# Cross keys stored once and copied at staging, wide sums in own attention, and context casts on GpSimd

**Trace summary.** The page is one execution under the profiler, slowest core; times in us unless marked ns, Lnnn a source line. Parts: engine busy times, 40 slices in busy tenths (PEclk is TensorE's granted clock), DMA queues, the critical chain, the costliest instruction groups (busy, mean ns, idle before and its releaser), DMA issues.

```text
span 356.6 us, 9180 instructions
## 1 busy us (share of the span) xinstructions
PE 326.9 (92%) x3631; PEld 170.0 (48%) x3631; DVE 199.3 (56%) x507; ACT 225.6 (63%) x344; POOL 8.3 (2%) x25
## 2 busy tenths in 40 slices
PE   7989999749999999999998799988999999999994
PEld 7445554424333333333343768973544444444432
DVE  7899999893432243224334767178654355344423
ACT  3679999996999999999999267042122222212211
POOL 3500000000000000000000000000000000000000
PEclk9999999978999999999999999699999999999999
DMA  7711210000000000000000899999799998983210
GB/s 249 259 61 61 65 54 0 2 0 2 2 3 3 2 0 2 2 2 2 2 2 2 317 356 384 347 373 334 220 378 369 363 340 272 374 271 119 62 62 31
DMA packets 19080, 51.23 MB, mean 144 GB/s; under 512 B 1457, under 2 KB 5729, under 8 KB 19041
## 3 DMA queue, kind: packets, MB, share of 16 engines
q1 hardware_dynamic: 14624, 37.71, 31.2%
q10 hardware_dynamic: 4416, 12.98, 10.3%
HBM read 68.26 MB, written 0.26 MB: 192 GB/s over the span
## 4 chain that ended last, share of the span: by engine, by line
PE 42%; ACT 32%; DVE 20%; issue 2%; DMA 2%; SPq 1%; ACTq 0%; DVEq 0%
ACT arena L1034 29%; PE proj L821 10%; PE scores L863 4%; PE scores L885 4%; PE scores L772 3%; DVE arena L1197 3%; DVE arena L1205 3%; PE scores L869 2%; PE scores L836 2%; DVE rs_h L1185 2%; DMA arena<-ctxT_dram 2%; DVE rs_y L1191 2%; PE proj L594 2%; DVE arena L1221 2%; DVE arena L1202 1%
## 5 line engine op out<-in xcount | busy, mean ns | idle before, releaser
L1034 ACT ACTIVATE arena<-scores 128x2048 f32<-128x2048 f32 x85 | 115.5, 1535 | 3.6 <-PE scores L576 3.5
L594 PE MATMUL proj<-arena 128*32 128x256 f32 x1024 | 73.8, 392 | 0.6 <-ACT arena L1034 0.6
L576 PE MATMUL scores<-arena 64*128 64x256 f16 x512 | 43.2, 276 | 10.5 <-ACT arena L1034 8.8
L500 PE MATMUL proj<-arena 128*128 128x512 f16 x192 | 45.7, 379 | 0.0
L1318 DVE TENSOR_SCALAR arena<-proj 128x256 f32 (+1 forms) x16 | 6.8, 424 | 64.7 <-PE proj L594 64.7
L576 PEld LDWEIGHTS scores<-arena 64*128 64x128 f16 x512 | 18.3, 95 | 46.8 <-ACT arena L1034 27.5
L821 PE MATMUL proj<-arena 128*32 128x352 f32 x448 | 38.9, 465 | 0.0
L594 PEld LDWEIGHTS proj<-arena 128*32 128x32 f32 x1024 | 24.9, 110 | 26.9 <-issue 18.4
L1430 DVE COPY arena<-scores 128x256 f32<-128x256 f32 x32 | 13.6, 425 | 30.2 <-PE scores L838 30.2
L968 ACT ACTIVATE arena<-scores 128x1024 f16 (+1 forms) x28 | 29.5, 1062 | 0.4 <-PE scores L520 0.4
L1095 ACT ACTIVATE arena<-scores 128x256 f16<-128x256 f32 x28 | 9.2, 381 | 26.9 <-PE scores L869 26.9
(11 more groups left out here) (226 smaller groups left out, 442.0 us busy)
## 6 DMA issues: line engine op xcount, KB each, us to landing
arena<-moe_w_dram SPq DMA_DIRECT2D x48, 480.0 KB
arena<-moe_w_dram SPq DMA_DIRECT2D x10, 1920.0 KB, 16.4
arena<-moe_w_dram ACTq DMA_DIRECT2D x6, 1920.0 KB, 10.8
arena<-ctxT_dram SPq DMA_DIRECT2D x8, 512.0 KB, 4.4
arena<-moe_w_dram SPq DMA_DIRECT2D x48, 48.0 KB
arena<-moe_w_dram SPq DMA_DIRECT2D x10, 192.0 KB, 17.0
arena<-moe_w_dram ACTq DMA_DIRECT2D x6, 192.0 KB, 13.0
arena<-shared_w_dram SPq DMA_DIRECT2D x1, 960.0 KB
```

Of the source, the lines that this page charges most:

```text
L500: last = nc.tensor.matmul(pj[c % 2][:, :], ctx_hl[:, slot, ch, at:at + P], wkv_hl[:, wh, kt, :], start=(kt == 0 and n == 0), stop=(kt == K ...
L576: last = nc.tensor.matmul(sc[s % 2][:, at:at + 256], k_stage[rows, n % 2, c * P:(c + 1) * P], q_stage[rows, n % 2, 0:256], start=True, sto ...
L594: last = nc.tensor.matmul(pj[n % 2][32 * j:32 * j + 32, 0:2 * P], v_stage[:, n % 2, (4 * cp + 2 * half + two) * 2 * VW:(4 * cp + 2 * half ...
L1034: nc.scalar.activation(probs[s % 4], sc[s % 2][:, 0:pairs * 1024], ACT.Exp, scale=XD ** -0.5 / QK_UP ** 2).then_inc(probs_ready, 1)
```

**Starting point.**

| what | us |
|---|---|
| median of 3 runs | 359.59 |
| profiled execution, its own time | 358.34 |
| its span in the trace | 356.6 |
| PE, ACT, DVE, POOL busy in the span | 326.9, 225.6, 199.3, 8.3 |
| DVE, ACT, PE busy from 40 to 60 us | 19.90, 19.57, 19.01 |
| ACT, DVE busy from 100 to 140 us | 40.00, 12.77 |
| GpSimd's memset of 128x1024 f32 | 1.93 |

**Computes.**

```python
def xattn(x, context, Wq, Wk, Wv):            # 32 heads of 8
    q = x @ Wq.T
    k_raw, v_raw = context @ Wk.T, context @ Wv.T
    kv = jnp.concatenate([k_raw, v_raw], axis=-1).reshape(b, m, 32, 8, 2)
    q, k = rmsnorm(q), rmsnorm(kv[..., 0])     # over the 8 values of a head
    attn = softmax(einsum('bhnd,bhmd->bhnm', q, k) * 8 ** -0.5)
    return einsum('bhnm,bhmd->bhnd', attn, kv[..., 1])
x = x + xattn(layernorm(x), ctx_2048, Wq, Wk, Wv)
x = x + own_attention(layernorm(x))            # 16 heads of 16
x = x + experts(layernorm(x))                  # 64 routed, top 6, and shared ones
```

**Change tried.** The normalised keys keep one copy of their high and low parts, 16 values per head instead of 32, so eight heads are turned in one transpose, and a chunk has 4 transposes and not 8. kT halves. Staging a unit now copies each half of the four heads' rows twice, in four copies of 32 partitions. The queries are spread into q_parts, zero elsewhere, with twice the transposes, and are read straight from q_all: they are staged no more. The first two units are staged before the keys of groups 6 and 7 are normalised. The high cast of context groups 3 to 7 is done by GpSimd. In own attention each sum is a matmul of up to 119 columns, of which the first 17 are kept (the rest are overwritten by the later heads), and one warming matmul is left out.

```diff
@@ -33,6 +34,7 @@
 UP_W = 2 * KT * FFN
 EXP_W = UP_W + D
 UNIT_W = QUAD * EXP_W
+SV_WIDE = 7
 LOW_W = QUAD * D
 XG_SLOTS = 3
 SIDE = 64
...
@@ -467,6 +470,13 @@
                                     base=SLOT - 1, pattern=[[0, 2], [SLOT, QUAD]],
                                     channel_multiplier=-1).then_inc(consts_done, 1)
 
+            for grp in range(3, GROUPS):
+
+                pool.wait_ge(ctx_in[grp % 2], 16 * (1 + grp // 2))
+                pool.wait_ge(kv_ready, GRP * (grp - 1))
+                nc.gpsimd.tensor_scalar(ctx_hl[:, grp % 2, 0, :], ctx_in_sb[:, grp % 2, :, :].rearrange("p k n -> p (k n)"),
+                                        CTX_UP, None, ALU.mult).then_inc(ctx_hi, 1)
+
 
         @block.tensor
         def _(pe):
...
@@ -515,9 +525,9 @@
                     pe.wait_ge(turn_free, grp * GRP + c - 1)
                 last_group = isinstance(grp, int) and grp == GROUPS - 1
                 dst = (pj[1] if last_group else (turn_bank, av)[c % 2])[:, :].bitcast(F16)
-                for g in range(NG):
-                    src = k32[:, slot, c * XH + 4 * g:c * XH + 4 * g + 4, :].rearrange("p h r -> p (h r)")
-                    last = nc.tensor.transpose(dst[:, g * P:(g + 1) * P], src, ident_h[:, :])
+                for t in range(NT):
+                    src = k_hl[:, slot, c * XH + 8 * t:c * XH + 8 * t + 8, :].rearrange("p h r -> p (h r)")
+                    last = nc.tensor.transpose(dst[:, t * P:(t + 1) * P], src, ident_h[:, :])
                 last.then_inc(turned, 1)
 
             def keep_warm(n, bank=sc[1]):
...
@@ -541,10 +551,10 @@
                     project(grp, grp, c)
             pe.wait_ge(q_normed, 1)
             for b in range(B):
-                dst = (turn_bank, av)[b][:, :].bitcast(F16)
-                for g in range(NG):
-                    src = q32[:, b * XH + 4 * g:b * XH + 4 * g + 4, :].rearrange("p h r -> p (h r)")
-                    last = nc.tensor.transpose(dst[:, g * P:(g + 1) * P], src, ident_h[:, :])
+                dst = q_bank[b].bitcast(F16)
+                for at in range(0, NG * 2 * P, P):
+                    src = q_parts[:, b * NG * 2 * P + at:b * NG * 2 * P + at + P]
+                    last = nc.tensor.transpose(dst[:, at:at + P], src, ident_h[:, :])
                 last.then_inc(q_turned, 1)
 
             def project_and_turn(i):
...
@@ -574,7 +584,7 @@
                             rows = slice(64 * two, 64 * two + 64)
                             at = q * 1024 + two * 512 + half * 256
                             last = nc.tensor.matmul(sc[s % 2][:, at:at + 256], k_stage[rows, n % 2, c * P:(c + 1) * P],
-                                                    q_stage[rows, n % 2, 0:256], start=True, stop=True,
+                                                    q_all[rows, UNITS[n][1], UNITS[n][0], :], start=True, stop=True,
                                                     tile_position=(64 * two, 0), skip_group_check=True)
                 last.then_inc(scores_ready, 1)
 
...
@@ -675,14 +685,20 @@
                                                ident[:, :])
                 last.then_inc(p_turned, 1)
 
+            sv_flat = sv[:, :, :, :].rearrange("p b h d -> p (b h d)")
+
             def self_weigh(u):
 
                 b, s = u // SQ, u % SQ
                 pe.wait_ge(pT_ready, u + 1)
                 for j in range(4):
-                    at = (4 * s + j) * 32
-                    last = nc.tensor.matmul((turn_bank, av)[b][:, at:at + SVW], sprobT[:, u % 2, j * P:(j + 1) * P],
-                                            sv[:, b, 4 * s + j, :], start=True, stop=True, skip_group_check=True)
+
+                    head = b * SH + 4 * s + j
+                    wide = min(SV_WIDE, B * SH - head) * SVW
+                    at = (4 * s + j) * SVW
+                    last = nc.tensor.matmul((turn_bank, av)[b][:, at:at + wide], sprobT[:, u % 2, j * P:(j + 1) * P],
+                                            sv_flat[:, head * SVW:head * SVW + wide], start=True, stop=True,
+                                            skip_group_check=True)
                 last.then_inc(o_ready, 1)
 
             units = B * SQ
...
@@ -700,7 +716,7 @@
                 if u >= 1:
                     self_weigh(u - 1)
                 if u == units - 1:
-                    keep_warm(3, sc[0])
+                    keep_warm(2, sc[0])
             keep_warm(4, sc[0])
             turn_h(1, h, o_norm, oT_turned)
             keep_warm(4, sc[1])
...
@@ -964,7 +980,7 @@
 
             def take_keys(grp, c):
                 act.wait_ge(turned, grp * GRP + c + 1)
-                src = (turn_bank, av)[c % 2][:, :].bitcast(F16).rearrange("p (g n) -> p g n", g=NG)
+                src = (turn_bank, av)[c % 2][:, 0:NT * P // 2].bitcast(F16).rearrange("p (t n) -> p t n", t=NT)
                 nc.scalar.activation(kT[:, :, bass.ts(grp * GRP + c, P)], src, ACT.Copy).then_inc(turn_free, 1)
 
             def roots(nth, n):
...
@@ -1185,7 +1201,7 @@
                 v.tensor_reduce(rs_h[:, 0:heads], sq.rearrange("p (h d) -> p h d", d=XD), AX,
                                 ALU.add).then_inc(sums_ready, 1)
 
-            def normalise(nth, raw, hi_lo, heads, lo_at):
+            def scale_heads(nth, raw, heads):
 
                 dve.wait_ge(roots_ready, nth)
                 step.then(v.reciprocal(rs_y[:, 0:heads], rs_x[:, 0:heads]))
...
@@ -1253,10 +1262,23 @@
             dve.wait_ge(q_out, 1)
             ask_roots(q_sq, B * XH)
 
-            normalise(2, q_raw, q32, B * XH, 2 * XD)
+            q_n, _ = scale_heads(2, q_raw, B * XH)
+            q_n = q_n.rearrange("p (u two m) d -> p u two m d", two=2, m=2)
+            dve.wait_ge(q_cleared, 1)
             step.wait()
-            q_halves = q32.rearrange("p h (half two d) -> p h half two d", half=2, two=2)
-            v.tensor_copy(q_halves[:, :, :, 1, :], q_halves[:, :, :, 0, :]).then_inc(q_normed, 1)
+            for m in range(2):
+                step(v.tensor_copy(q_rows[:, :, m, :, 0, m, 0, :], q_n[:, :, :, m, :]))
+            for m in range(2):
+                step.wait_older(1)
+                step(v.tensor_tensor(q_rows[:, :, m, :, 1, m, 0, :], q_n[:, :, :, m, :], q_rows[:, :, m, :, 0, m, 0, :],
+                                     ALU.subtract))
+            for m in range(2):
+                step.wait_older(1)
+                both = q_rows[:, :, m, :, :, m, :, :].rearrange("p u two copy dup d -> p u (two copy) dup d")
+                last = v.tensor_copy(both[:, :, :, 1, :], both[:, :, :, 0, :])
+                if m == 0:
+                    step(last)
+            last.then_inc(q_normed, 1)
             may_split(0, 2, 32)
             split_ctx_hi(0)
             step.wait()
...
@@ -1271,9 +1293,14 @@
                 if grp >= 2:
 
                     dve.wait_ge(turned, GRP * grp - GRP)
-                for hs in normalise(grp + 3, kraw[:, slot, :], k32[:, slot, :, :], GRP * XH, XD):
+                n3, parts = scale_heads(grp + 3, kraw[:, slot, :], GRP * XH)
+                hi_lo = k_hl[:, slot, :, :]
+                for hs in parts:
                     step.wait_older(1)
-                    last = v.tensor_copy(k32[:, slot, hs, 2 * XD:], k32[:, slot, hs, 0:2 * XD])
+                    step(v.tensor_copy(hi_lo[:, hs, 0:XD], n3[:, hs, :]))
+                for hs in parts:
+                    step.wait_older(1)
+                    last = v.tensor_tensor(hi_lo[:, hs, XD:], n3[:, hs, :], hi_lo[:, hs, 0:XD], ALU.subtract)
                     if hs.stop < GRP * XH:
                         step(last)
                 last.then_inc(normed, 1)
...
@@ -1281,35 +1308,28 @@
 
             def stage(slot, b, g):
 
-                v.tensor_copy(k_stage[:, slot, :], kT[:, bass.ds(g, 1), b * CTX:(b + 1) * CTX].rearrange(
-                    "p g n -> p (g n)"))
+                t, at = g // 2, 64 * (g % 2)
+                for i in range(2):
+                    for copy in range(2):
+                        to = 64 * i + 32 * copy
+                        v.tensor_copy(k_stage[to:to + 32, slot, :], kT[at + 32 * i:at + 32 * i + 32, t, b * CTX:(b + 1) * CTX])
                 v.tensor_copy(v_stage[:, slot, 0:V_ROW],
-                              v_all[:, bass.ds(g, 1), b * CPB:(b + 1) * CPB, :].rearrange("p g c n -> p (g c n)"))
-                for j in range(4):
-                    rows = slice(32 * j, 32 * j + 32)
-                    last = v.tensor_copy(q_stage[rows, slot, j % 2 * P:(j % 2 + 1) * P],
-                                         q_all[rows, bass.ds(g, 1), b, :].rearrange("p g n -> p (g n)"))
-                last.then_inc(staged, 1)
+                              v_all[:, g:g + 1, b * CPB:(b + 1) * CPB, :].rearrange("p g c n -> p (g c n)")).then_inc(staged, 1)
 
 
             for grp in range(GROUPS):
-                if 0 < grp < GROUPS - 2:
-                    may_split(grp % 2, grp + 2, 16 * (1 + (grp + 2) // 2))
```

(48 more changed lines are left out.)

**Outcome.** Change in run time: -1.6%.

The changed kernel takes 353.99 us, the median of 4 runs (353.04 to 354.92), against 359.69 us for the kernel before in the same comparison: a ratio of 0.9844, 95% interval 0.9809 to 0.988, so it is faster by 1.2 to 1.9%. The forecast was 352.6 us in a range of 349.5 to 356.2. The time lies in the range, but the 5 us of the two traces (span 351.6 us after 356.6) do not come from where they were forecast.

A forecast was written before the change was run, and what follows sets the result against it. VectorE was taken to bound the kernel while the context is projected. Context -7 us, queries +1, staging +1, last groups -2, own attention zero: -7 us in all, giving 352.6 us, range 349.5 to 356.2.

The forecast's parts named there:

- put this stage at zero: Own attention: wide sums' cost and 2 us back if the wider work keeps the clock were put at zero together.
- The wider sums were taken to cost 0.3 us a unit: Own attention: wide sums cost about 0.3 us for each unit on 0.80; the same sum took 1.52 at half clock.
- The context stage was forecast at 7 us: Context projection: period near 6.5 us after 7.6; five groups save 1.0 to 1.1 us each, three more 0.6 each.
- 2 won back at the last groups: Last two context groups: shorter takes, turns and copies give back about 2 us.
- That VectorE bounds the stage and that the duplicate copy of the keys and the cast of the context's high fp16 part stand on its path: Context projection: VectorE's chain, about 14 to 62 us, loses copy (0.42 us plus 0.18 issue) and high cast (0.60 us).
- That this cast, moved to GpSimd for five groups, costs nothing there: Context projection: from the second group on, the change takes the high cast's 0.60 us a group off VectorE.
- That queries cost about 1 us at the start: Start of the kernel: queries double their transposes and takes, perhaps 1 us lost.
- That staging the first units ahead of the keys of group 6 costs 1 us: Ahead of group 6's keys: four key copies add 2 us, half of it filling the wait for the roots.
- That staging hides behind the exponentials later: Cross attention: later staging hides behind ScalarE's exponentials, which leave VectorE two thirds idle.
- That the change could end slower through a cast of over 4 us or a blocked VectorE, with half clock staying: Slower case: GpSimd's cast delays the low cast 1.5 us in five groups, half clock stays: 362 us, chance 0.03.

**Why the total held and the sum behind it did not.**

The kernel fell from 359.69 to 353.99 us, and the two traces differ by 5 us. The main cause is TensorE's clock in own attention, 3.2 of the 5 us. The wide sums keep it at full speed, and the stage goes from 37.02 to 33.83 us. With the sums alone made wide in the kernel before, the stage takes 33.84 us and the kernel 354.96 us; with the sums made narrow in the changed kernel, the clock falls to half between 220 and 222 us and the stage takes 36.78 us. The prediction had put this stage at zero, 2 us back from the clock against about as much for the wider sums of the eight units. Both terms were mis-sized. The wider sums were taken to cost 0.3 us a unit, for which no row stood, and cost 0.09 (1.05 us after 0.96 for the eight instructions of a unit, both at full clock). And the clock gave back more than 2 us, since the warming matmuls and transposes beside the sums ran at half clock too: from the first of the last two units' sums to the output projection 7.94 us passed before (222.34 to 230.28), and 4.49 now (220.43 to 224.92), one warming matmul fewer among them (at most 0.24 us). That the total came out near the forecast is luck: own attention gave 3.2 us where none were forecast, and the context stage gave 2 us where 7 were forecast.

The context stage was forecast at 7 us, with 1 us lost on queries and 1 on staging and 2 won back at the last groups. By the end of the last exponential only 2.01 us came (195.03 to 193.02). The steps:

- **That VectorE bounds the stage and that the duplicate copy of the keys and the cast of the context's high fp16 part stand on its path: right.** With the copy gone and no cast beside it, one group took 6.32 us after 7.60; 6.5 was forecast.
- **That this cast, moved to GpSimd for five groups, costs nothing there: wrong, and the step that failed.** It takes 2.90 to 3.32 us there (0.69 on VectorE), and it begins when the projection of a group ends; four times of five VectorE subtracts the keys just then. One of the two subtracts of a group then takes 1.525 us and not 0.684. So a group takes 7.17 or 7.42 us where 6.5 was forecast. With the cast put back on VectorE and all else kept, every subtract took 0.684 to 0.686 us, a group took 6.93 us, the last exponential ended 2.00 us earlier and the kernel took 351.77 us after 353.99. The sum had counted each of the five casts as 0.4 to 0.5 us saved (1.0 to 1.1 us a group, less 0.60 for the copy and its issue), 2 to 2.5 us. They cost 2 us instead; this miss of 4 to 4.5 us is most of the 5 us that the stage fell short. No run took the rest apart.
- **That queries cost about 1 us at the start: no run took it alone.** With the cast on VectorE, TensorE waited 1.64 us for ScalarE's take of the queries (3.65 us for both batches), and the period in which that wait fell was 7.48 us where the later ones took 6.93: 0.55 us more.
- **That staging the first units ahead of the keys of group 6 costs 1 us: too low at its place, about right in the end.** With the staging back at its old place and all else kept, the kernel took 352.41 us: the keys of group 6 were ready 2.50 us earlier, the first exponential came 1.32 us earlier, and the last one ended 0.85 us earlier.
- **That staging hides behind the exponentials later: right.** Cross attention took 118.73 us after 119.07, with four copies of 0.684 us for each unit.
- **That the change could end slower through a cast of over 4 us or a blocked VectorE, with half clock staying: only its middle part came.** VectorE was held 0.84 us at a time, the cast stayed under 4 us, and the clock stayed full in own attention.
- **A term that the sum left out: the half clock around the start of cross attention.** TensorE's clock was granted at 0.50 from 70 to 80 us after the change, when TensorE had been busy 0.65 us of the 4 us from 66 to 70; before the change it was at 0.50 from 76 to about 83 us. Four transposes of the last keys took 0.62 us in the changed kernel and 0.41 us with the cast on VectorE, where they ran before the clock had fallen so far. What the longer stretch costs in all no run took alone.

The Trainium skill (SBUF — State Buffer, section "Who interferes with whom") says that a VectorE instruction with two inputs in SBUF contends with a GpSimd instruction that reads SBUF. It also says (same page, section "Summary: rules for kernel authors") that the second of the two to issue is blocked until the first is done. The first statement agrees here: the subtract, with two inputs, went from 0.684 to 1.525 us, and the reduce behind it, still beside the cast, kept its 1.21 us. The second does not show in this trace: beside the cast of 45.64 to 48.96 us the first subtract, begun at 45.65 us, kept 0.69 us, and the slow one ended at 47.78.

What stays open: what else of the context stage fell short, and what the half clock around the start of cross attention costs; whether a cast issued at another point of the group would cost less, and whether the gains of the cast on VectorE and of the later staging add up.

**What to carry over.**

Before work is moved to an idle engine, look at what the first engine does at the moment the moved work will run: here 0.60 us a group was taken off VectorE, and 0.84 us came back on another instruction of it. A stage whose clock falls is priced by its instructions at both clocks, the neighbours too, and not only by the ones that are changed. A right total can hide two errors that cancel, so compare the stages and not only the times.

**What was not expected of the hardware.**

- Next to a GpSimd cast a VectorE subtract of 128x512 took 1.525 us instead of 0.684, while a reduce of 128x1024 with one input kept 1.21 us. In the first group two other instructions were held too, as the timeline of the changed kernel shows beside the cast of 21.64 to 24.54 us, where they take 1.29 and 0.76 us otherwise:

```profile
21.19 2.13 DVE L1213 SCALAR_TENSOR_TENSOR arena<-arena,rs_y 128x512 f32<-128x512 f32 x2
23.24 1.58 DVE L1300 CAST arena<-arena 128x512 f16<-128x512 f32 x2
```

  Each pair was held by 0.82 to 0.84 us, much less than the 2.90 us of the cast.
- A sum of 119 columns costs little more than one of 17: 1.05 us for the eight instructions of a unit, after 0.96 us. But with the sums at 119 columns TensorE's clock stayed full to the end of own attention, and with them at 17 it fell to half, in the kernel before and in the changed one alike.
